# Splitting long VectorE operations into pieces of 256 to 512 columns, and moving one scaling to ScalarE

## The diff under test

A helper cuts a count into slices of 4 rows. The scaling of x in the sort by source, the layer norm's subtract and multiply, the addition ahead of it, and the one-hot of the edge MLP are done slice by slice (4 rows of 64 are 256 columns, 4 of 128 are 512); the one-hot of the sort's high digit goes by 8 rows of 49. The semaphore is raised by the last piece. The multiplication of layer 0's sums by the degree factor leaves DVE in `place_and_relate` and is done by ScalarE in "e0": `bank_out` takes its existing other branch, eight activations of 64 columns per bank in place of one copy of 512.

```diff
+PIECE = 4
+def pieces(count):
+    return [slice(a, min(a + PIECE, count)) for a in range(0, count, PIECE)]
...
     def hots(self, t0, count, hot_h, hot_l):
-        nc.vector.tensor_tensor(hot_h, bc(self.bhb[:, part].unsqueeze(2), [P, count, BH]),
-                                bc(digit[:, :].unsqueeze(1), [P, count, BH]), ALU.is_equal)
+        for a in range(0, count, 2 * PIECE):
+            n = min(2 * PIECE, count - a)
+            nc.vector.tensor_tensor(hot_h[:, a:a + n, :], bc(self.bhb[:, t0 + a:t0 + a + n].unsqueeze(2), [P, n, BH]),
+                                    bc(digit[:, :].unsqueeze(1), [P, n, BH]), ALU.is_equal)
...
-                    nc.vector.tensor_tensor(xc[h][:, :, :], xc[h][:, :, :],
-                                            bc(K["dis"][:, c * HC:(c + 1) * HC].unsqueeze(2), [P, HC, D]), ALU.mult
-                                            ).then_inc(s_y, 1)
+                    scale = K["dis"][:, c * HC:(c + 1) * HC]
+                    for k in pieces(HC):
+                        op = nc.vector.tensor_tensor(xc[h][:, k, :], xc[h][:, k, :],
+                                                     bc(scale[:, k].unsqueeze(2), [P, k.stop - k.start, D]), ALU.mult)
+                    op.then_inc(s_y, 1)
...
-                nc.vector.tensor_scalar(hot[g % HOTS][:, :, :].rearrange("p k e -> p (k e)"), keyrow[g % HOTS][:, :],
-                                        K["slots"][:, 0:1], None, ALU.is_equal).then_inc(s_turned, 1)
+                keys = keyrow[g % HOTS][:, :].rearrange("p (k e) -> p k e", e=P)
+                for k in pieces(GS):
+                    op = nc.vector.tensor_scalar(hot[g % HOTS][:, k, :], keys[:, k, :], K["slots"][:, 0:1], None,
+                                                 ALU.is_equal)
+                op.then_inc(s_turned, 1)
...
             def norm(c, n):
-                if n == 0:
+                if n == 1:
                     dve.wait_ge(s_in[h], 32 * (c // 2 + 1))
                     if c >= 1:
                         dve.wait_ge(s_c, c)
-                    nc.vector.tensor_tensor(value[:, :, :], got_a[h][:, :, :],
-                                            bc(K["dis"][:, c * CH:(c + 1) * CH].unsqueeze(2), [P, CH, D]), ALU.mult
-                                            ).then_inc(s_v, 1)
-                if n == 1:
-                    dve.wait_ge(s_v, c + 1)
-                    nc.vector.tensor_tensor(value[:, :, :], value[:, :, :], got_x[h][:, :, :], ALU.add
-                                            ).then_inc(s_value, 1)
+                    for k in pieces(CH):
+                        op = nc.vector.tensor_tensor(value[:, k, :], got_a[h][:, k, :], got_x[h][:, k, :], ALU.add)
+                    op.then_inc(s_value, 1)
...
-        stair_pass(nc, "e0", K, orders["S"], 0, y0, agg0, fresh=listing["S"], ...)
+        stair_pass(nc, "e0", K, orders["S"], 0, y0, agg0, scale=K["dis"], fresh=listing["S"], ...)
```

More of the change, by code:

```diff
@@ L2006, in norm @@
                         dve.wait_ge(s_done, c)
-                    nc.vector.tensor_tensor(cent[:, :, :], value[:, :, :], bc(mean[:, :].unsqueeze(2), [P, CH, D]),
-                                            ALU.subtract).then_inc(s_c, 1)
+                    for k in pieces(CH):
+                        op = nc.vector.tensor_tensor(cent[:, k, :], value[:, k, :],
+                                                     bc(mean[:, k].unsqueeze(2), [P, k.stop - k.start, D]), ALU.subtract)
+                    op.then_inc(s_c, 1)
                 if n == 5:
@@ L2018, in norm @@
                         dve.wait_ge(s_out[h], 16 * (c // 2))
-                    nc.vector.tensor_tensor(result[h][:, :, :], cent[:, :, :],
-                                            bc(rstd[:, :].unsqueeze(2), [P, CH, D]), ALU.mult).then_inc(s_done, 1)
+                    for k in pieces(CH):
+                        op = nc.vector.tensor_tensor(result[h][:, k, :], cent[:, k, :],
+                                                     bc(rstd[:, k].unsqueeze(2), [P, k.stop - k.start, D]), ALU.mult)
+                    op.then_inc(s_done, 1)
             def evacuate(w):
@@ L2720, in gnn @@
         order_sources(nc, K, sorts["S"], xp, y0)
-        stair_pass(nc, "e0", K, orders["S"], 0, y0, agg0, fresh=listing["S"], sort=sorts["D"], extra=ews, turned=keyrows)
+        stair_pass(nc, "e0", K, orders["S"], 0, y0, agg0, scale=K["dis"], fresh=listing["S"], sort=sorts["D"], extra=ews, turned=keyrows)
         place_and_relate(nc, K, sorts["D"], xp, agg0, x1, xw, wall)
```

## The program it belongs to

```python
edge_index = jnp.stack([src, dst])
x = _layernorm(x + _L0_gnn_ref(x, edge_index), axis=-1)
x = _layernorm(x + _L1_gnn_ref(x, L1_gnn_W, edge_index, edge_type_8, 50000, 50000), axis=-1)
x = _layernorm(x + _L2_gnn_ref(x, src, dst, edge_weight1, ...), axis=-1)
x = _layernorm(x + _L3_gnn_ref(x, edge_index, ...), axis=-1)

def _L0_gnn_ref(x, edge_index):
    row, col = (edge_index[0], edge_index[1])
    deg = jax.ops.segment_sum(jnp.ones(row.shape[0], dtype=x.dtype), row, num_segments=n)
    deg_inv_sqrt = jnp.where(deg > 0, jax.lax.rsqrt(jnp.maximum(deg, 1.0)), 0.0)
    norm = deg_inv_sqrt[row] * deg_inv_sqrt[col]
    msgs = x[col] * norm[:, None]
    return jax.ops.segment_sum(msgs, row, num_segments=n)
```

## Where the time went without the edit

| | |
|---|---|
| time before, median of 3 (range) | 5023.36 us (5016.13 to 5026.83) |
| time of the profiled execution / its span | 5016.37 / 5014.6 us |
| busy: PE, DVE, ACT, POOL | 3620.0, 2133.0, 1329.9, 2935.3 us |

### Profiler output for the unedited kernel

The page is one execution under the profiler, slowest core; times in us unless marked ns, Lnnn a source line. Parts: engine busy times, 40 slices in busy tenths (PEclk is TensorE's granted clock), DMA queues, the critical chain, the costliest instruction groups (busy, mean ns, idle before and its releaser), DMA issues. The chain is left out here.

```text
span 5014.6 us, 72142 instructions
## 1 busy us (share of the span) xinstructions
PE 3620.0 (72%) x19787; PEld 2963.1 (59%) x19787; DVE 2133.0 (43%) x4838; ACT 1329.9 (27%) x2839; POOL 2935.3 (59%) x2834
## 2 busy tenths in 40 slices
PE   4665457675878246775898889888995777867778
PEld 3331157664333036674798656776774667767678
DVE  8999833435898012223211112432552222522225
ACT  1110001111565101113111345443441222222225
POOL 1777867775778767774677730000116777277753
PEclk9776655555898655555555799999995555755559
DMA  3003211112888331113655655554654111311115
GB/s 128 3 3 104 93 47 52 50 51 76 318 334 314 118 126 27 27 27 145 194 151 148 181 180 180 189 177 170 234 202 152 27 27 27 120 27 27 27 37 181
DMA packets 311482, 589.49 MB, mean 118 GB/s; under 512 B 178785, under 2 KB 180702, under 8 KB 292960
## 3 DMA queue, kind: packets, MB, share of 16 engines
q1 hardware_dynamic: 146819, 465.93, 25.9%
q0 software_dynamic: 87808, 66.01, 6.4%
q10 hardware_dynamic: 76506, 53.12, 3.2%
HBM read 286.68 MB, written 310.95 MB: 119 GB/s over the span
## 5 line engine op out<-in xcount | busy, mean ns | idle before, releaser
L1276 PE MATMUL e_ring<-e_msgs,e_hot 128*128 x6272 | 1387.4, 422 | 584.0 <-DVEq L1148 584.0
L1276 PEld LDWEIGHTS e_ring<-e_msgs,e_hot 128*128 128x128 f32 x6272 | 1351.9, 331 | 621.2 <-issue 621.2
L1025 POOL DMA_INDIRECT e_msgs<-y,index_D x784 | 739.8, 944 | 341.1 <-issue 219.7
L1140 DVE TENSOR_TENSOR e_hot<-e_nodes,keys_D 128x2048 f32<-128x2048 f32 x147 | 336.9, 2292 | 1105.6 <-SPq L1064 1062.6
L603 POOL DMA_INDIRECT list_S<-s_place,s_target x392 | 427.4, 1090 | 212.9 <-issue 118.6
L603 POOL DMA_INDIRECT list_D<-d_place,d_target x392 | 452.6, 1155 | 160.6 <-issue 118.0
L2410 POOL TENSOR_TENSOR n_sq<-n_cent 128x1792 f32<-128x1792 f32 x14 | 44.4, 3172 | 790.4 <-DVE n_cent L2305 790.4
L1584 POOL DMA_INDIRECT m_far<-x,index_S x392 | 403.1, 1028 | 133.9 <-issue 109.1
L1025 POOL DMA_INDIRECT e_msgs<-y,index_S x392 | 397.0, 1013 | 135.4 <-issue 110.3
L1025 POOL DMA_INDIRECT e_msgs<-x_by_relation,index_D x392 | 372.9, 951 | 134.4 <-issue 110.0
L1374 ACT ACTIVATE rows_late<-e_ring,dinv 128x64 f32<-128x64 f32 x784 | 170.9, 329 | 757.7 <-PE e_ring L1276 757.7
(11 more groups left out here) (394 smaller groups left out, 5514.0 us busy)
## 6 DMA issues: line engine op xcount, KB each, us to landing
x_by_relation<-d_stage SPq DMA_DIRECT2D x98, 1024.0 KB
m_keyrow<-keys_by_step SPq DMA_DIRECT2D x49, 512.0 KB, 5.2
rows<-pairs_by_edge SPq DMA_DIRECT2D x49, 512.0 KB, 4.0
messages<-rows SPq DMA_DIRECT2D x98, 256.0 KB, 2.1
rows<-messages SPq DMA_DIRECT2D x49, 512.0 KB, 3.9
sums<-m_stage ACTq DMA_DIRECT2D x98, 256.0 KB, 2.3
n_in<-sums SPq DMA_DIRECT2D x14, 1792.0 KB, 8.2
s_xc<-x_padded SPq DMA_DIRECT2D x28, 448.0 KB, 3.8
```

What stands on the lines that cost most here:

```text
L1025: pool.indirect_dma_start(out=msgs[:, (i % HELD) * D:(i % HELD + 1) * D], out_offset=None, in_=source, in_offset=bass.IndirectOffsetOnAxis ...
L1140: nc.vector.tensor_tensor(hot[g % 2][:, :, :], bc(nodes[:, 0:P].unsqueeze(1), [P, GS, P]), bc(order["keys"][:, g * GS:(g + 1) * GS].unsque ...
L1276: mm = nc.tensor.matmul(ring[:, bass.ds(bucket, D)], hot[g % 2][:, k, :], msgs[:, bass.ds(tile, D)], start=False, stop=False, skip_group_c ...
```

## Forecast, written ahead of the run

POOL's chain of 392 indirect transfers was taken to set the end in the touched stages. Gains of 45 (placement), 19 (sort), 8 (e0) and 10 us (edge MLP) summed to 82 us: 4,942 us predicted, range 4,905 to 4,985.

## Timing with the edit

The edit saved 2.5% of the run time.

The kernel takes 4895.75 us (median of 4 executions, 4891.51 to 4897.58) against 5019.74 us of before (median of 4): a ratio of 0.975, with a 95% interval of 0.9737 to 0.9762.

The account below looks back on a forecast made before the run.

Parts of the forecast that it names:

- The mechanism of the wait: Touched stages: POOL's 392 chained transfers set the end; one begun inside a 2.02 us subtraction takes 2.16 us, ending after it.
- The term of placement: Placement stage: of 74 us excess in the transfers, 45 us expected back from the removed multiplication and the pieces.
- some 0.3 us for each transfer: Placement: the delay that pieces still cost each transfer they meet, as short operations in a row do.
- Edge MLP: TensorE bounds its first part; the second waits for spilled gathers; 49 one-hots x 0.3 us, less some: 10 us gain.
- Sort by source: 28 scalings x 1.0 us, reduced because DVE gets longer by 5 us and 2 us at the start: 19 us gain.
- Pass e0: Seven 3.0 us one-hots, about 1.4 us each, 10 us, less 2 us of ScalarE's longer last bank: 8 us gain.
- The rival forecast: DVE's pieces never let POOL in, transfers wait for the whole longer series; might end at 5,035 us; chance of slower 0.03.

## Afterwards

### Why the gain was forecast and came out half as large again

**Main cause: shown.** POOL could not finish its part of an indirect transfer while certain long VectorE operations ran, and with operations of 256 to 512 columns it gets in between. In before, 68 of the 392 transfers of the placement stage took over 1.1 us, and every one of them ended 0.84 to 0.88 us after the end of a `tensor_tensor`. In the placement stage, where POOL alone sets the end, the 392 transfers had 74 us above 0.965 us each; cut into pieces they have 385.5 - 392 x 0.965 = 7 us, and the stage went from 587.1 to 520.1 us. With the pieces alone, the scaling left on VectorE, the kernel took 4897.5 us; with the whole change 4895.75; with the move to ScalarE alone 5010.3, against 5022.5 of before. So the pieces make nearly the whole gain of 124 us.

**The mechanism of the wait was forecast rightly**: POOL's chain of transfers sets the end, and a transfer begun inside a long operation ends after it. Pieces of 896 columns in placement, the same arithmetic in fewer operations, gave 4916.75 us, so the length of one operation decides, not VectorE's total work. The Trainium skill, "SBUF — State Buffer", section "SBUF: two separate sides", describes an exclusive lock on the port pair that VectorE and GpSimd share: a VectorE operation takes it in a 2-port mode, or with two inputs in SBUF against a GpSimd operation that reads SBUF, and it is held for the whole instruction; during a 2-port operation GpSimd can't write the descriptors of its own DMAs. By the transfers that end 0.84 us after the operation that they met, and by the pieces that let them in, the traces agree with a wait for the whole instruction; which part of POOL's work waits, no run here shows. The subsection "Who interferes with whom" of that page infers that a `tensor_tensor` leaves descriptor generation alone; here additions, subtractions and multiplications with both inputs in SBUF did hold up indirect transfers, 2.16 us in place of 0.97, so for these the measurement decides. With its statement that `tensor_reduce` never contends on trn2 the trace agrees (0.97 us beside a reduction of 2.01 us), and a one-hot of 2.27 us with an operand in PSUM left its neighbour at 0.95 us.

**The term of placement was mis-sized: 45 us forecast, 67 measured. This is the step that failed.** The forecast left "some 0.3 us for each transfer" that meets the pieces: of an excess of 74 us it expected 45 back, so about 29 would have stayed. The 0.3 had been read beside short degree operations in the sort by source, where POOL and VectorE had fallen into a rhythm in which every transfer paid. In placement the 83 transfers that meet a piece of the addition, the subtraction or the last multiplication have a mean of 1.02 us, some 0.06 above the others (counted in the timeline), and only 12 of 392 take over 1.1: the remaining excess is 7 us.

**Edge MLP: 10 us forecast, 20.4 measured, and by another path.** The forecast said that TensorE bounds the first part of the stage, and that the gain comes in the second, which waits for the gathered rows. This step failed too: TensorE's first part shrank from 362.0 to 341.9 us, while the time between the parts (342.0 us) and the second part (279.8 and 279.6 us) stayed. TensorE bounded the first part only by its busy share: it also waited 21.6 us there for VectorE's one-hots, and 4.3 us after the change. SyncE stores POOL's gathered rows and fetches the next keys, from which VectorE makes the one-hots, in one order, so late gathers held up the keys. With the MLP's one-hot alone left whole the kernel took 4920.35 us and TensorE waited 21.0 us again.

**Sort by source: 19 us forecast, 26.7 in the profiles.** With the 28 scalings alone left whole the kernel took 4921.6 us, 26 more than with all pieces. The forecast counted the transfers beside the scalings, but not that the others, beside the short degree operations, could leave the slow rhythm in which each took 1.27 us. Transfers of over 1.5 us, 17 of them in before and 1 after, cost 22 us above 0.965 each and then 4; those of 1.1 to 1.5 us, 60 and 15 of them, cost 16 and then 3. The forecast did foresee that VectorE gets longer, but by 7 us: it ends this stage at 624.3 us, 16 later than the 608.0 of before, and now after POOL (615.5), so this stage has little left to give on POOL's side.

**Pass e0: 8 us forecast, 9.5 measured.** ScalarE's eight activations of one bank took 1.74 us where the copy took 0.59, with over 7 us of waiting for TensorE ahead of them: off the path but for the last banks, as the forecast said. Of the move, 3 us of loss here and 5 us of gain in placement leave about 2 us.

The four measured terms make 123.6 us (26.7 + 9.5 + 67.0 + 20.4), and 82 were forecast; 22 of the difference of 42 come from placement, 10 from the MLP, 8 from the sort. The rival forecast, that VectorE goes from piece to piece without letting POOL in, is excluded by the largest `list_D` transfer, 1,277 ns beside series of 2.43 us.

### What to carry to other kernels

Where GpSimd issues indirect transfers back to back and its queue sets the end of a stage, compare the transfers' mean with their median: here a mean of 1,155 over a median of 967 ns showed the time that neighbours took, and the timeline showed which. Cut the VectorE operations that hold them up into pieces of some 256 columns: each further piece cost VectorE about 0.07 us ((2.43 - 2.02) / 6) and nearly nothing of the delay was left, and VectorE had that time to spare. Here the operations that held them up were `tensor_tensor` with both inputs in SBUF (additions, subtractions, multiplications, comparisons) and the MLP's `tensor_scalar` comparison, but not a reduction (2.01 us), not a `tensor_tensor` with an operand in PSUM, and not a reciprocal of 2.60 us from SBUF to SBUF (0.97 us beside it): the timeline decides, and not the length alone. Before an engine is called the bound of a stage by its busy share, look at what its few waits end on: a queue that does two jobs in one order carries one job's delay into the other.

### What the runs showed that was not expected

- Two engines that alternate on short operations can fall into a rhythm: transfers beside the same degree operations took 1.27 us each in one stretch and 0.98 in another. In the second kind of stretch VectorE pays in their place: of the 784 comparisons of 392 columns in the sort by source, 57 took over 0.40 us in before and 132 after the change, where most take 0.31. This may bear on the spread of single executions, 34 us (4,997 to 5,031, 13 executions) in before and 30 us with only the scalings left whole, against 6 us after the change. It is not shown: just one execution of each kernel was profiled, and with the scalings in pieces but the placement operations in pieces of 896 columns one execution of four took 4954.93 us, 38 above the next.
- Short pieces cost more per column, and unevenly: a 2,048-column comparison from 16-bit keys took 1,311 ns whole, and its four pieces have a mean of 494 ns each. It cost nothing here, because VectorE had the time.
